# Field order, block sizes, moved weight subtractions and a split of the last first-layer tiles in a CIN tower

## The diff under test

Fields come in the order 8 looked up, 4 gathered, 12 looked up, 15 gathered. The blocks of layer 0 start at 0, 96, 216 and 336 (before: 0, 112, 224, 336); contraction goes three tiles behind, and the four of block 0 stand ahead of block 1's turns. The tiles of the last two blocks (8 of 28) and their w0 are split in high and low fp32r parts and contracted in three passes. VectorE's picks, sums and products are in another order; the subtractions of w1 stand behind all products but for the last pieces, those of w2, with their copies, in the loop of layer 1 (steps 3 to 10). w0 comes and is folded in two parts, ids and constants come in one DMA, w1 starts to load earlier, ScalarE copies two picked banks out of PSUM, and TensorE begins with seven matmuls of zeros.

```diff
-ORDER = LOOKED_UP[:8] + GATHERED[:8] + LOOKED_UP[8:] + GATHERED[8:]
+ORDER = LOOKED_UP[:8] + GATHERED[:4] + LOOKED_UP[8:] + GATHERED[4:]
...
-NEAR = {0: 2, 1: 2, 4: 3, 5: 4, 6: 6}
+NEAR = {0: 1, 1: 2, 3: 3, 4: 4, 5: 6}
...
-STARTS = [0, 112, 224, 336, 462, 588, 711]
+STARTS = [0, 96, 216, 336, 462, 588, 711]
...
-LAG = 2
+LAG = 3
+SPLIT = 5
+SPLIT_TILE = NT * SPLIT
+FOLD1 = 2
+NSEL = 8
+MOVED = 4
...
+        def z_high(n):
+
+            return tile_of(PH[:, 1], n % NT)
+
+        def z_low(n):
+            return tile_of(PL[:, 1], n % NT)
+
+        W0H = tile_of(PH[:, 0], NT - 1)[:, 0:(NBLK - SPLIT) * O]
+        W0L = tile_of(PL[:, 0], NT - 1)[:, 0:(NBLK - SPLIT) * O]
+        W0_SPLIT = W0A[:, SPLIT * O:]
...
-            sp.dma_start(W0A, a["w0a"]).then_inc(w0_in, 16)
-            sp.dma_start(W0B, a["w0b"]).then_inc(w0_in, 16)
+            for dst, src in ((W0A, a["w0a"]), (W0B, a["w0b"])):
+                sp.dma_start(dst[:, 0:FOLD1 * O], src[:, 0:FOLD1 * O]).then_inc(w0_first, 16)
+            for dst, src in ((W0A, a["w0a"]), (W0B, a["w0b"])):
+                sp.dma_start(dst[:, FOLD1 * O:], src[:, FOLD1 * O:]).then_inc(w0_in, 16)
             sp.dma_start(cb0[:], a["b0"]).then_inc(b0_in, 16)
-            sp.wait_ge(x_ready, len(TBANKS))
             for k in range(2):
                 for q in range(WCUT):
                     if k:
                         sp.wait_ge(w1l_ready, q + 1)
+                    elif q:
+                        sp.wait_ge(x_ready, (3, 5, 6)[q - 1])
                     sp.dma_start(RAW[q], a[f"w{k + 1}"][:, cut(q)]).then_inc(w_in[k][q], 16)
...
-                if n == 2:
+                if n == 1:
...
+            for g in range(MOVED, len(TBANKS)):
+                width = len(TBANKS[g]) * TILES[TBANKS[g][0]] * D
+                act.wait_ge(picked, g + 1)
+                nc.scalar.copy(SELP[g][:, 0:width], PICK[g][:, 0:width]).then_inc(moved, 1)
...
-                    nc.scalar.copy(ZF[0:r, n % NZF, :], TZ[n % NTZ][0:r, :]).then_inc(zf_ready, 1)
-                    if n in (8, 10, 12, 14):
-                        weight_high(0, n // 2 - 4)
-                    if n in (16, 19, 22, 25):
-                        weight_high(1, n // 3 - 5)
+                    dst = ZF[:, n % NZF, :] if n < SPLIT_TILE else z_high(n)
+                    nc.scalar.copy(dst[0:r], TZ[n % NTZ][0:r, :]).then_inc(zf_ready, 1)
+                    if n in (5, 8, 11, 14):
+                        weight_high(0, (n - 5) // 3)
+                    if n == 10:
+                        act.wait_ge(w0_folded, 2)
+                        nc.scalar.copy(W0H, W0_SPLIT).then_inc(w0h_ready, 1)
...
+                    if n == 2 and u in (3, 5, 7, 9):
+                        weight_high(1, (u - 3) // 2)
...
             pick_masked(0)
+            pick_sum(0)
+            products(0)
             pick_masked(1)
-            pick_sum(0)
             pick_sum(1)
-            products(0)
             products(1)
             products(2)
+            dve.wait_ge(w0_first, 32)
+            fold_w0(0, FOLD1)
             pick_masked(2)
+            pick_sum(2)
             products(3)
-            dve.wait_ge(w0_in, 32)
-            fold_w0(0, 2)
-            for g in range(3, len(TBANKS)):
-                pick_masked(g)
-            pick_sum(2)
+            pick_masked(3)
+            pick_sum(3)
             products(4)
-            pick_sum(3)
-            fold_w0(2, NBLK)
-            products(5)
+            pick_masked(4)
+            pick_masked(5)
             pick_sum(4)
             pick_sum(5)
+            products(5)
+            dve.wait_ge(w0_in, 32)
+            fold_w0(FOLD1, NBLK)
             products(6)
-            for c in range(7, len(FIRST)):
-                products(c)
-                weight_low(0, c - 7)
-            weight_low(0, 3)
-            for q in range(WCUT):
-                weight_low(1, q)
+
+            def z_rest(n):
+                r = ROWS[n // NT]
+                dve.wait_ge(zf_ready, n + 1)
+                if n >= SPLIT_TILE + NT:
+                    dve.wait_ge(z_used, n - NT + 1)
+                high = tile_of(PHf[:, 1], n % NT)
+                nc.vector.tensor_tensor(z_low(n)[0:r], TZ[n % NTZ][0:r, :], high[0:r], ALU.subtract).then_inc(zl_ready, 1)
+
+            products(7)
+            products(8)
+            dve.wait_ge(w0h_ready, 1)
+            nc.vector.tensor_tensor(W0L, W0_SPLIT, tile_of(PHf[:, 0], NT - 1)[:, 0:(NBLK - SPLIT) * O],
+                                    ALU.subtract).then_inc(w0l_ready, 1)
+            products(9)
+            weight_low(0, 0)
+            for n in range(SPLIT_TILE, NT * NBLK):
+                z_rest(n)
+                if n - SPLIT_TILE in (0, 3, 6):
+                    weight_low(0, 1 + (n - SPLIT_TILE) // 3)
...
+                    if b == 3 and u in (4, 6, 8, 10):
+                        weight_low(1, (u - 4) // 2)
...
-                if n >= NTZ:
+                if NTZ <= n < SPLIT_TILE + NTZ:
                     pe.wait_ge(zf_ready, n - NTZ + 1)
+                elif n >= NTZ:
+                    pe.wait_ge(zl_ready, n - NTZ - SPLIT_TILE + 1)
...
-                pe.wait_ge(zf_ready, n + 1)
-                nc.tensor.matmul(T0[j][:], W0[0:r, i, :], ZF[0:r, n % NZF, :], start=(i == 0),
-                                 stop=(i == NBLK - 1)).then_inc(z_used, 1)
-
+                if n in (0, FOLD1 * NT):
+                    pe.wait_ge(w0_folded, 1 if n == 0 else 2)
+                if n in (2, 3):
+                    pe.wait_ge(masked, n + 1)
+                if n == SPLIT_TILE:
+                    pe.wait_ge(w0l_ready, 1)
+                if i < SPLIT:
+                    pe.wait_ge(zf_ready, n + 1)
+                    nc.tensor.matmul(T0[j][:], W0[0:r, i, :], ZF[0:r, n % NZF, :], start=(i == 0),
+                                     stop=False).then_inc(z_used, 1)
+                else:
+                    pe.wait_ge(zl_ready, n - SPLIT_TILE + 1)
+                    cols = slice(O * (i - SPLIT), O * (i - SPLIT) + O)
+                    nc.tensor.matmul(T0[j][:], W0H[0:r, cols], z_high(n)[0:r], start=False, stop=False)
+                    nc.tensor.matmul(T0[j][:], W0L[0:r, cols], z_high(n)[0:r], start=False, stop=False)
+                    nc.tensor.matmul(T0[j][:], W0H[0:r, cols], z_low(n)[0:r], start=False,
+                                     stop=(i == NBLK - 1)).then_inc(z_used, 1)
+
+            def keep_busy(count, bank):
+
+                for _ in range(count):
+                    nc.tensor.matmul(PS[bank][:, 0:128], ZERO[:], ZERO[:], start=True, stop=True)
...
+            pe.wait_ge(zero_ready, 2)
+            keep_busy(7, 0)
...
+                if n == NT:
+                    for m in range(NT - LAG, NT):
+                        contract(m)
+                if n in (2, 3):
+                    pe.wait_ge(moved, n - 1)
                 turn(n)
-                if n - LAG in (0, 2 * NT):
-                    pe.wait_ge(w0_folded, 1 if n == LAG else 2)
-                if n >= LAG:
+                if n >= LAG and not NT - LAG <= n - LAG < NT:
```

More of the change, by code:

```diff
@@ L105, in cin_tower @@
         X = emb[:].rearrange("b (m d) -> b m d", d=D)
-        CONST = sb("CONST", [128, SMALL + 2 + max(TILES)])
+        CONST = sb("CONST", [128, SMALL + 2 + max(TILES) + BC])
         EYE_SMALL, ROW, LESS_ROW = CONST[0:SMALL, 0:SMALL], CONST[:, SMALL:SMALL + 1], CONST[:, SMALL + 1:SMALL + 2]
-        COUNT = CONST[:, SMALL + 2:]
+        COUNT = CONST[:, SMALL + 2:SMALL + 2 + max(TILES)]
+        idt = CONST[0:SMALL, SMALL + 2 + max(TILES):].bitcast(i32)
         eye = sb("eye", [128, 128])
         EYE = eye[:]
-        idt = sb("idt", [SMALL, BC], i32)
         lowt = sb("lowt", [SMALL, BC], i32)
@@ L147, in cin_tower @@
         ZF = part(zf_at, NZF * BANK).rearrange("p (z n) -> p z n", n=BANK)
-        RAW = [part(raw_at + piece * q, piece) for q in range(WCUT)]
+        RAW = [part(raw_at + piece * ((q + 3) % WCUT), piece) for q in range(WCUT)]
         table_size = sum(TILES) * D
@@ L201, in cin_tower @@
         selw_acted, selw_vectored, oh_acted = sem("selw_acted"), sem("selw_vectored"), sem("oh_acted")
-        idx_in, const_in, idt_in = sem("idx_in"), sem("const_in"), sem("idt_in")
+        idx_in, const_in, moved = sem("idx_in"), sem("const_in"), sem("moved")
         table_in = [sem(f"table_in{g}") for g in range(5)]
-        w0_in, b0_in, bias_in, top_in = sem("w0_in"), sem("b0_in"), sem("bias_in"), sem("top_in")
+        w0_first, w0_in, b0_in, bias_in, top_in = sem("w0_first"), sem("w0_in"), sem("b0_in"), sem("bias_in"), sem("top_in")
         w_in = [[sem(f"w_in{k}_{q}") for q in range(WCUT)] for k in range(2)]
@@ L210, in cin_tower @@
         picked, masked, x_ready = sem("picked"), sem("masked"), sem("x_ready")
-        w0_folded = sem("w0_folded")
+        w0_folded, w0h_ready, w0l_ready = sem("w0_folded"), sem("w0h_ready"), sem("w0l_ready")
```

(47 more changed lines are left out.)

## The computation

```python
e = stack([tbl_f[ids[:, f]] for f in range(39)])          # 1024 x 39 x 16
prev = e
for k in range(3):                                         # 128 maps in each layer
    z = einsum('bmd,bhd->bdmh', e, prev).reshape(b, 16, 39 * h)
    t = einsum('bdc,co->bdo', z, w[k]) + b[k]              # w0 1521 x 128, w1 and w2 4992 x 128
    t = transpose(t, (0, 2, 1)); t = t / sqrt(sum(t * t))
    logit.append(t); prev = t
z = sum(concatenate(logit, 1), -1)                         # 384 a sample
h = relu(concat([z, dense_ctx]) @ W_top1 + b_top1); h = relu(h @ W_top2 + b_top2)
y = h @ W_top3
```

## Baseline

| what | before |
|---|---|
| time, median of 3 (lowest to highest) | 297.12 us (297.1 to 297.58) |
| the profiled execution's own time | 295.67 us |
| its span, slowest core (core 3); all cores | 293.6 us; 288.2 to 293.6 us |
| PE busy, share of the span | 277.5 us, 95% |
| DVE busy | 246.1 us, 84% |
| ACT busy | 228.0 us, 78% |
| POOL busy | 221.9 us, 76% |
| PE in the chain that ended last | 67% of the span |
| mean granted TensorE clock, core 3 and core 2 | 0.988 and 1.000 |
| granted clock of core 3 in 15 to 25 us | 0.66 |

### Its profile

One profiled execution on the slowest core, in us unless ns is written; L12 is line 12 of the kernel. 1 busy time (PEld: TensorE's weight loads), 2 busy tenths in 40 slices (PEclk: granted clock), 3 DMA queues, 4 the chain that ended last, 5 costly groups with the idle time before them and its releaser, 6 DMA issues.

```text
span 293.6 us, 4999 instructions; the slowest of 8 cores (288.2 to 293.6 us)
## 1 busy us (share of the span) xinstructions
PE 277.5 (95%) x1298; PEld 223.3 (76%) x1298; DVE 246.1 (84%) x798; ACT 228.0 (78%) x780; POOL 221.9 (76%) x214
## 2 busy tenths in 40 slices
PE   3729999999999999999999999989999999999996
PEld 3726666588878888888888888868888888888885
DVE  5099694588798798899889988999898899889882
ACT  4204696798798788988988989859988888888831
POOL 5578400069879799998999999859999999999930
PEclk9969999999999999999999999999999999999999
DMA  6700966040000000000000000000000000000000
GB/s 145 192 4 7 306 220 195 10 176 0 2 1 2 0 2 0 1 1 2 0 1 1 2 0 1 2 2 0 1 3 0 0 0 4 0 0 0 4 0 0
DMA packets 4304, 9.48 MB, mean 32 GB/s; under 512 B 1357, under 2 KB 2083, under 8 KB 4276
## 3 DMA queue, kind: packets, MB, share of 16 engines
q1 hardware_dynamic: 3494, 8.98, 10.1%
q0 software_dynamic: 608, 0.16, 0.7%
q10 hardware_dynamic: 174, 0.03, 0.1%
HBM read 9.16 MB, written 0.00 MB: 31 GB/s over the span
## 4 chain that ended last, share of the span: by engine, by line
PE 67%; DVE 4%; issue 0%; ACT 0%
PE bank L836 21%; PE bank L838 21%; PE bank L837 21%; DVE ARENA L671 2%; PE bank L878 1%; PE bank L866 1%; PE bank L809 1%; PE bank L803 1%; PE bank L876 1%; PE bank L903 1%; DVE rb L604 0%; PE bank L897 0%; DVE ARENA L650 0%; DVE ra L602 0%; DVE ARENA L639 0%
## 5 line engine op out<-in xcount | busy, mean ns | idle before, releaser
L301 POOL TENSOR_TENSOR ARENA<-ARENA 128x512 f32<-128x512 f32 x188 | 195.0, 1066 | 22.4 <-ACT ARENA L449 17.6
L449 ACT ACTIVATE ARENA<-bank,emb 128x128 f32<-128x128 f32 x636 | 180.4, 386 | 20.9 <-PE bank L838 17.8
L671 DVE SCALAR_TENSOR_TENSOR ARENA<-bank,emb,ARENA 128x128 f32<-128x128 f32 x518 | 149.6, 344 | 5.6 <-PE bank L838 2.7
L836 PE MATMUL bank<-WH,PH 128*128 128x512 f32 x320 | 125.9, 394 | 0.0
L838 PE MATMUL bank<-WH,PL 128*128 128x512 f32 x320 | 123.5, 386 | 0.0
L837 PE MATMUL bank<-WL,PH 128*128 128x512 f32 x320 | 122.8, 384 | 0.0
L836 PEld LDWEIGHTS bank<-WH,PH 128*128 128x128 f32 x320 | 60.1, 188 | 13.0 <-ACT ARENA L449 0.4
L838 PEld LDWEIGHTS bank<-WH,PL 128*128 128x128 f32 x320 | 60.0, 188 | 12.3
L837 PEld LDWEIGHTS bank<-WL,PH 128*128 128x128 f32 x320 | 60.2, 188 | 11.2 <-issue 0.2
L735 PEld LDWEIGHTS bank<-eye,ARENA 128*112 128x112 f32 (+2 forms) x112 | 16.9, 184 | 20.0 <-issue 19.4
L393 ACT COPY ARENA<-bank 112x512 f32<-112x512 f32 (+2 forms) x28 | 16.2, 587 | 19.4 <-PE bank L735 18.2
(11 more groups left out here) (90 smaller groups left out, 144.3 us busy)
## 6 DMA issues: line engine op xcount, KB each, us to landing
ARENA<-in_w SPq DMA_DIRECT2D x8, 624.0 KB, 5.5
ARENA<-in_near SPq DMA_DIRECT2D x4, 256.0 KB
ARENA<-in_wt SPq DMA_DIRECT2D x1, 768.0 KB
ARENA<-in_wt SPq DMA_DIRECT2D x1, 512.0 KB
ARENA<-in_w0a SPq DMA_DIRECT2D x1, 448.0 KB
ARENA<-in_w0b SPq DMA_DIRECT2D x1, 448.0 KB
ARENA<-in_near SPq DMA_DIRECT2D x1, 320.0 KB
emb<-in_tbl,idx POOLq DMA_INDIRECT x19, 7.0
```

The lines of the kernel that those rows point to most:

```text
L301: return nc.gpsimd.tensor_tensor(dst, one, two, ALU.add)
L449: ins = nc.scalar.activation(V[:, v % NV, O * i:O * i + O], U[place(g) % NRING][:, O * i:O * i + O], ACT.Copy, scale=X[:, m, u % D:u % D + 1])
L671: nc.vector.scalar_tensor_tensor(dst, U[place(g) % NRING][:, O * i:O * i + O], X[:, m, u % D:u % D + 1], ZERO[:] if fresh else accD[:, u % ...
L836: nc.tensor.matmul(dst, PH[:, k, d, :], WH[:, k, cols], start=True, stop=False)
```

## Timing with the edit

Faster: a run takes 1.2% less time than it did.

| what | before | after |
|---|---|---|
| time, median (lowest to highest), 4 runs each | 297.11 us (296.68 to 297.58) | 293.49 us (292.79 to 294.98) |
| ratio, with its 95% interval | | 0.9884 (0.9842 to 0.9927) |
| the profiled execution's own time | 295.67 us | 294.98 us |
| its span, slowest core; all cores | 293.6 us; 288.2 to 293.6 us | 293.0 us; 287.4 to 293.0 us |
| first turn, mean of the 8 cores | 17.5 us | 13.8 us |

The changed kernel is 3.6 us faster here. In a second group of runs it took 294.59 us against 297.2 us, medians of 8 and 19 runs, so 2.6 us less; the ratio of that group, 0.9929 (0.9903 to 0.9954), makes it 2.1 us. Either way it is faster, by about one per cent.

What follows compares the result with a forecast made beforehand. It took the start of TensorE's chain of products for layers 1 and 2 as the bound. Terms of -4.0 - 1.0 + 1.5 + 0.5 = -3.0 us, and 0.5 us more gained by the clock, gave 293.6 us, range 290.6 to 296.5.

Steps and rivals of the forecast that it cites:

- The first turn: TensorE's first turn in layer 0, let start behind three products with the fourth behind it, was put at 17.6 us.
- The gain of the early start: Ahead of the loop, an earlier first turn and earlier release of block 1 were to gain 2.3 + 1.7 = 4.0 us.
- what later gathers and VectorE's queue take back of it: Ahead of the loop, VectorE's tile subtractions, three weight subtractions and later last gathers were to cost 1.5 us.
- The split of eight tiles: In layer 0, eight contractions as three single passes each were to save 0.13 us a tile, 1.0 us in all.
- The subtractions moved into the loop: Four weight subtractions and as many ScalarE copies in layer 1's loop, mostly hidden by six banks, were to cost 0.5 us.
- The clock: Less idleness was to keep the clock of the slowest core higher, a gain of 0.5 us.
- The strongest way to the other side: Gathers and VectorE's queue delay blocks 4 to 6 and layer's end 5 us, loop pays 2: about 299 us; slower: 0.11.

## Afterwards

### Why the prediction came out right, and where its steps were off

I forecast 293.6 us from 297.1 us, and 293.49 us was measured (3.6 us of gain in the first group of runs, 2.6 us in a second). That the sum came out so close is luck: several steps were off and cancelled, and what the cores that set the time gained came in part from something that I had not seen.

**The cause of the gain.** Cores 1 and 3 set the time of the kernel before: their mean spans were 294.7 and 294.4 us, those of the others 289.8 to 291.2 us. The change brought these two to 290.9 us each and the others down by 0.7 us only. All of it arises ahead of the loop of layers 1 and 2, as from the loop's start to the end both kernels take 235.2 to 235.4 us on every core. Two things in the change made it, and they work together. The first is the new order of fields, blocks and VectorE's work, with the rest of the change. With that but eight gathers issued ahead of GpSimd's wait for the picks (TensorE's look-ups) as before, cores 1 and 3 had mean spans of 293.2 and 291.4 us, 2.3 us less than before, and cores 4 to 7 started the loop at 50.5 us in place of 54.8 us, behind a first turn at 13.5 us in place of 16.8 us. The second is the cut of the early gathers from eight to four, which took another 1.4 us off cores 1 and 3, as VectorE's first masked multiply, on core 3 at 14.89 us with eight, was then at 9.8 us or earlier on every core. The division in 2.3 and 1.4 us rests on two runs and is rough, and which part of the new order gives how much was not tested one by one. The cut is of no use by itself: in the kernel before it brought all cores level but at 299.25 us, 2.4 us slower. In the new order it pays on the cores that set the time, since the first three products need only four gathers, and it costs the others nearly all that the order gave them.

**The first turn: forecast 17.6 us, measured 13.8 us as a mean, 14.2 us at the latest.** I worked it out from the slowest core before, where VectorE's second masked multiply of looked-up fields had waited until 14.75 us, and took that wait as fixed. It belonged to the eight early gathers: with four in the kernel before, it ran at 10.93 us on that core. On the average core the first turn moved from 17.5 to 13.8 us.

**The gain of the early start (forecast 4.0 us) and what later gathers and VectorE's queue take back of it (forecast 1.5 us): this is the step that failed.** I named both causes, but charged 1.5 us for the two. In the changed kernel VectorE waits 9.0 to 9.6 us for gathers as a mean over the cores, and TensorE 2.90 and 1.91 us ahead of blocks 3 and 4 on the slowest core of the profile. With eight early gathers the loop of cores 4 to 7 started 4.6 us earlier: that is the price of the late gathers there, three times the charge. I had not followed GpSimd's queue: fifteen gathers behind the picks, at 1.25 us each and more where a product held them, put the last one at 37.5 us against 31.5 us before (means over the cores). So of 3.7 us at the first turn only 0.9 us was left at the start of the loop, as means over the cores. Two opposite tests agree. With the first turn of the changed kernel held back by 5.4 us the loop started only 2.4 us later; with the first turn held back by 5.8 us and eight gathers early, it started 6.2 us later on cores 4 to 7. Either hold also lowered the clock at the first turns: four of them took 3.3 to 3.6 us, where 2.0 us is usual, so part of either delay is the clock's.

**The split of eight tiles: forecast 1.0 us, measured 0.5 us** from the 21st turn to the loop, and 0.1 us in the time, too little to tell from none. Between turns the saving was as large as forecast: a step of 1.14 us in place of 1.30 us. But only four of the eight contractions stand between turns. The sum took 0.86 us for a contraction in fp32, said to come from 2.74 us for six passes; those rows make 0.91 us, 0.86 us is the pace between turns, and back to back it is 0.76 us (in the changed kernel with all tiles in fp32). So for the last four, with 0.82 us each, the split saved nothing.

**The subtractions moved into the loop: forecast 0.5 us, measured 0.1 us at most.** The loop takes 221.5 us before and 221.6 us after.

**The clock: forecast a gain of 0.5 us.** In the kernel before, the slowest core had 0.66 of full clock in 15 to 25 us, after the idleness ahead of the first turn, and its first four turns and two contractions took 4.95 us where the later pace makes 3.5 us, so about 1.5 us went there. That is gone, but the two gaps ahead of blocks 3 and 4 brought the clock of the slowest core down to 0.50 in 40 to 42 us, which took 1.7 us there: nothing was gained between these two cores. Over the runs the mean clock of cores 1 and 3 did rise, from 0.990 to 0.995; how much time that gave them was not separated.

The strongest way to the other side, late gathers at 5 us and a loss of 2 us in the loop, was right in its first half: the late gathers cost 4.6 us on cores 4 to 7. The kernel was faster all the same because the first turn came 3.8 us earlier than forecast and the loop lost 0.1 us at most.

### What to carry to other kernels

When one engine's queue issues the loads of several stages, write down the time of each issue after the change: cutting four gathers from the front moved all that follow, and the wait came up some 15 us later, ahead of blocks 3 and 4. Where the time is that of the slowest core, look at the spans of all cores over several runs before you say what bounds the kernel; two cores had their own limit here, and a cost on the six others did not show. A hold of one wait, as an experiment, tells how much of an early start is slack, if the clock that the longer idleness costs is counted apart.

### What the runs showed of the hardware

**Eight early gathers held the release of the picks on some cores.** With eight gathers issued while the tables come in, VectorE's first masked multiply started at 10.4 to 14.9 us on cores 0 to 3 and at 6.9 to 8.7 us on cores 4 to 7, in the same program. With the first turn held as well, it was 8.9 to 13.1 us against 7.0 to 8.7 us. With four gathers it started at 7.1 to 9.8 us on all. TensorE's rows for those picks don't explain it: they start at 6.62 us on core 3 and at 5.79 us on core 4. They do run slower on core 3 (36 picks in 7.28 us, against 40 in 5.09 us), but core 1 has the same median as core 4, 275 ns a pick, and its multiply started at 13.45 us, and core 1 of the changed kernel has core 3's median, 421 ns, and its multiply started at 9.2 us. What holds the release was not isolated: the DMA queues are busy all through this stretch on either kind of core. The Trainium skill, Perfetto Trace Analysis, section "Tensor Engine Instruction (MATMUL, LD_WEIGHTS)", says that the end of a TensorE instruction in a profile is estimated from its size, and that the semaphore goes out once PSUM has acknowledged the bytes. By that rule the start of VectorE's row is the better witness here; the trace agrees in so far as the multiply started up to 7.9 us later on one core than on another with TensorE's rows starting within 1 us.

**A product on VectorE holds GpSimd's gather.** A gather takes 0.94 us, but in the changed kernel (slowest core) two that were issued just after a large product had begun took 2.88 and 3.32 us, and ended 0.82 and 0.81 us after the product's end (32.02 against 31.20 us, 39.39 against 38.58 us). Four more that ran into a product took 1.29 to 2.37 us and ended 0.81 to 0.82 us after it too. The Trainium skill, SBUF — State Buffer, section "Who interferes with whom", says that a VectorE instruction with two SBUF inputs contends with a GpSimd instruction that reads SBUF, and that the later one waits until the first is done. The trace agrees: the products have two SBUF inputs, and the gather got through about one gather's time after each product. No run here took the products away to test it.
